# Two layers of a graph network: the sorted rows in four parts instead of three

### What does this kernel compute?

```python
h = relu(layernorm(x))
msg = h[src] @ W_msg.T + b_msg + edge_embed[edge_type]
x = x + gru(segment_sum(msg, dst), h)
h = relu(layernorm(x))
z = (1 + eps) * h + segment_sum(h[dst], src)
z = z @ W1.T + b1
x = x + relu(batchnorm(z)) @ W2.T + b2
```

### Which lines change?

The parts become 640, 640, 256 and 128 tiles (before: 896, 512 and 256). With the parts' blocks and rounding to 16 steps they have 47, 47, 23 and 15 chunks of sums (before: 63, 39 and 23). The first three are summed beside the picks at 4, 6 and 8 chunks per pair (before: the first two, at 4 and 6), in pairs 25 to 36, 44 to 51 and 52 to 54 (before: 32 to 47 and 48 to 54). The padding covers 4 x 98 blocks, not 3 x 98. In the set-up the digit work starts at turn 6, not 3, ScalarE clears PSUM banks before it clears Y, and VectorE makes `sblkE` and `skeyE` earlier. The loads of x for the end come in pieces of ten blocks.

```diff
-DIG_AT = 3
+DIG_AT = 6
-PASSES = (896, 512, 256)
-SUM_RATE = (4, 6)
+PASSES = (640, 640, 256, 128)
+SUM_RATE = (((PAIRS, 4),), ((PAIRS, 6),), ((PAIRS, 8),))
-XB = 5
+XB = 10
+XPIECES = 16 * -(-BLOCKS // XB)
...
-        s, n, rate = FIRST_C[z], SCHUNKS[z], SUM_RATE[z]
-        plan.append((a, a + 1, s, rate, rate))
...
+        at, s, end = max(a, at), FIRST_C[z], FIRST_C[z + 1]
+        for pairs, rate in SUM_RATE[z]:
+            full = min(pairs, (end - s) // rate)
...
             def fin_in(i, n=RSLOTS * XB):
-                for h in range(2):
...
+                for a in range(0, n, XB):
+                    w = min(XB, n - a)
...
-            zero_y(3 * SW, Y.shape[1])
-            act.wait_ge(S("fields_read"), 1)
-            act.wait_ge(S("loc_out"), 16)
-            zero_y(0, 3 * SW).then_inc(S("y_zero"), 1)
...
             for g in range(G):
                 nc.scalar.copy(bank(1 + g), zeros_b[:, :]).then_inc(S("agg_zero"), 1)
+
+            zero_y(3 * SW, Y.shape[1])
+            act.wait_ge(S("fields_read"), 1)
+            act.wait_ge(S("loc_out"), 16)
+            zero_y(0, 3 * SW).then_inc(S("y_zero"), 1)
...
+            tmp = fldi[2][:, 0:TILES]
+            vs.memset(sblkE[:, TILES:TILES + G], 0.0)
+            link(vs.tensor_scalar(tmp, srcI, 7, None, ALU.logical_shift_right))
+            link(vs.tensor_copy(sblkE[:, 0:TILES], tmp))
+            link(vs.tensor_scalar(tmp, srcI, P - 1, None, ALU.bitwise_and))
+            link(vs.tensor_copy(skeyE[:, :], tmp))
 
             dve.wait_ge(S("starts_ps_s"), 1)
...
             dve.wait_ge(S("picked"), GROUPS)
+            dve.wait_ge(S("sum_done"), (OV + 2) * GPC)
...
             pe.wait_ge(S("bank_clear"), TGROUPS + GPC)
+            pe.wait_ge(S("bank_free"), OV * GPC)
```

More of the change, by code:

```diff
@@ L101, in pick_phases @@
         a = -(-(-(-(TILES_BY[z] + BLOCKS) // CH)) // 2)
-        assert at <= a
         plan.append((at, a, None, 0, 0))
-        s, n, rate = FIRST_C[z], SCHUNKS[z], SUM_RATE[z]
-        plan.append((a, a + 1, s, rate, rate))
[L106 to L111, removed]
+        at, s, end = max(a, at), FIRST_C[z], FIRST_C[z + 1]
+        for pairs, rate in SUM_RATE[z]:
+            full = min(pairs, (end - s) // rate)
+            lone = int(s == FIRST_C[z])
+            if lone:
+                plan.append((at, at + 1, s, rate, rate))
+            plan.append((at + lone, at + full, s + lone * rate, rate, rate))
+            at, s = at + full, s + full * rate
+            if full < pairs and s < end:
+                plan.append((at, at + 1, s, end - s, rate))
+                at, s = at + 1, end
+        assert s == end
     assert at <= PAIRS
@@ L598, in fin_in @@
             def fin_in(i, n=RSLOTS * XB):
-                for h in range(2):
-                    sp.dma_start(H[:, ds(i * (RSLOTS * XB * F) + h * (n // 2 * F), n // 2 * F)].rearrange("p (b f) -> p b f", f=F),
-                                 x1v[:, ds(i * (RSLOTS * XB) + h * (n // 2), n // 2), :]).then_inc(S("fin_x"), 16)
+                for a in range(0, n, XB):
+                    w = min(XB, n - a)
+                    sp.dma_start(H[:, ds(i * (RSLOTS * XB * F) + a * F, w * F)].rearrange("p (b f) -> p b f", f=F),
+                                 x1v[:, ds(i * (RSLOTS * XB) + a, w), :]).then_inc(S("fin_x"), 16)
             sp.wait_ge(S("sum_done"), OV * GPC)
@@ L1158, in _ @@
             vs.tensor_copy(fld[1].bitcast(bf16)[:, 0:SW], LOC).then_inc(S("loc_ready"), 1)
+            tmp = fldi[2][:, 0:TILES]
[4 more added lines that the diff above has]
+            link(vs.tensor_copy(skeyE[:, :], tmp))
             dve.wait_ge(S("starts_ps_s"), 1)
             dve.wait_ge(S("fields_moved"), 8)
-            early = NPASS - 1
-            starts, firsts = fldi[1][:, 896:896 + NPASS * NBK], fld[1][:, 1200:1200 + NPASS * NBK]
+            early = 2
+            starts, firsts = fldi[1][:, 896:896 + NPASS * NBK], fld[1][:, 1300:1300 + NPASS * NBK]
             vs.tensor_copy(starts[:, 0:early * NBK], bank(7)[:, 256:256 + early * NBK])
-            link(vs.tensor_copy(starts[:, early * NBK:], bank(3)[:, 256:256 + NBK]))
+            link(vs.tensor_copy(starts[:, early * NBK:], bank(3)[:, 256:256 + (NPASS - early) * NBK]))
             link(vs.tensor_scalar(starts, starts, 7, None, ALU.logical_shift_right))
@@ L1188, in _ @@
             link(vs.tensor_tensor(lastv, lastv, low, ALU.bitwise_or))
[L1189 to L1194, removed]
             nc.vector.sem_inc(S("fields_read"), 1)
@@ L1264, in sum_blocks @@
             def sum_blocks():
-                tmp = digits.bitcast(bf16)[:, 0:SS * (BLOCKS - 1)].rearrange("p (s b) -> p s b", s=SS)
+                cuts = (0, SS // 2, SS)
                 vs.tensor_scalar(step_at, const("step"), float(P), None, ALU.mult)
@@ L1269, in sum_blocks @@
                 for z in range(NPASS):
-                    link(vs.tensor_tensor(tmp, step_at.unsqueeze(2).to_broadcast([P, SS, BLOCKS - 1]),
-                                          base_s[:, z, 1:BLOCKS].unsqueeze(1).to_broadcast([P, SS, BLOCKS - 1]), ALU.is_ge))
-                    link(vs.tensor_reduce(part_s, tmp, axis=AX.X, op=ALU.add))
+                    for a, b in zip(cuts, cuts[1:]):
+                        tmp = digits.bitcast(bf16)[:, 0:(b - a) * (BLOCKS - 1)].rearrange("p (s b) -> p s b", s=b - a)
+                        link(vs.tensor_tensor(tmp, step_at[:, a:b].unsqueeze(2).to_broadcast([P, b - a, BLOCKS - 1]),
+                                              base_s[:, z, 1:BLOCKS].unsqueeze(1).to_broadcast([P, b - a, BLOCKS - 1]),
+                                              ALU.is_ge))
+                        link(vs.tensor_reduce(part_s[:, a:b], tmp, axis=AX.X, op=ALU.add))
                     link(vs.tensor_tensor(bstep_s, bstep_s, part_s, ALU.add))
@@ L1443, in add_b2 @@
                 if r == 0:
-                    dve.wait_ge(S("fin_x"), i * 32 + 32)
+                    dve.wait_ge(S("fin_x"), XPIECES if isinstance(i, int) and i == FBODIES - 1 else i * 64 + 64)
                 w = XLAST if isinstance(i, int) and i == FBODIES - 1 else XB
@@ L1568, in _ @@
                     for z in range(NPASS):
-                        o = bank(7)[:, 256 + z * NBK:256 + (z + 1) * NBK] if z < NPASS - 1 else bank(3)[:, 256:256 + NBK]
+                        o = bank(7 if z < 2 else 3)[:, 256 + z % 2 * NBK:256 + (z % 2 + 1) * NBK]
                         m = mm(o, digits[0:DROWS, D_COL + z:D_COL + z + 1].to_broadcast([DROWS, P]),
```

### Where does the old version spend its time?

The page is one execution under the profiler, slowest core; times in us unless marked ns, Lnnn a source line. Parts: engine busy times, 40 slices in busy tenths (PEclk is TensorE's granted clock), DMA queues, the critical chain, the costliest instruction groups (busy, mean ns, idle before and its releaser), DMA issues.

```text
span 5927.5 us, 81761 instructions
## 1 busy us (share of the span) xinstructions
PE 3199.7 (54%) x17495; PEld 2613.2 (44%) x17496; DVE 2686.4 (45%) x4814; ACT 1607.8 (27%) x3268; POOL 3369.4 (57%) x3536
## 2 busy tenths in 40 slices
PE   4455555555555555555693333333344656667757
PEld 4344443444444444444472232232333656556656
DVE  6555555555555555655472011011001444445657
ACT  4322222222222222222343222222221212221137
POOL 0655555555555556665425666666666665665554
PEclk8555555555555556555696565555555887888889
DMA  4222222222222211111122222221222444444555
GB/s 137 79 60 59 60 59 58 59 58 59 60 58 59 60 56 43 42 43 41 33 79 74 70 72 73 70 72 68 74 71 95 154 150 149 151 154 164 179 182 187
DMA packets 316378, 514.30 MB, mean 87 GB/s; under 512 B 73398, under 2 KB 231785, under 8 KB 300237
## 3 DMA queue, kind: packets, MB, share of 16 engines
q1 hardware_dynamic: 209293, 286.59, 14.7%
q0 software_dynamic: 106944, 226.05, 12.1%
HBM read 331.72 MB, written 180.64 MB: 86 GB/s over the span
## 4 chain that ended last, share of the span: by engine, by line
issue 27%; another core or an unknown queue 25%; PE 19%; SPq 12%; DVE 6%; ACT 4%; DMA 2%; ACTq 2%; DVEq 1%; POOL 1%; POOLq 0%
PE ps L1763 6%; SPq L466 5%; PE ps L1748 5%; SPq L467 4%; PE ps L1617 2%; DMA rows_by_src<-sb_cf 2%; SPq L482 1%; PE ps L1787 1%; DVE sb_Y L1407 1%; ACT sb_ring L891 1%; ACTq L887 1%; PE ps L1760 1%; PE ps L1639 1%; DVE sb_blks L1214 1%
## 5 line engine op out<-in xcount | busy, mean ns | idle before, releaser
L678 POOL DMA_INDIRECT sb_ring<-msg_table,sb_idxslot x1664 | 1580.3, 950 | 1178.7 <-SPq L484 717.4
L708 POOL DMA_INDIRECT rows_by_src<-sb_ring,sb_idxslot x1664 | 1653.0, 993 | 974.4 <-issue 512.9
L1748 PE MATMUL ps<-sb_H,sb_oh 128*128 x3520 | 739.1, 371 | 1168.5 <-issue 688.6
L1748 PEld LDWEIGHTS ps<-sb_H,sb_oh 128*128 128x128 f32 x3520 | 630.6, 266 | 1270.2 <-issue 1268.6
L1617 PE MATMUL ps<-sb_ring,sb_oh 128*128 x3520 | 890.5, 430 | 461.3 <-SPq L480 308.8
L1617 PEld LDWEIGHTS ps<-sb_ring,sb_oh 128*128 128x128 f32 x3520 | 768.8, 319 | 533.0 <-issue 529.4
L807 ACT CAST sb_counts<-ps 54x512 bf16<-54x512 f32 x440 | 254.3, 578 | 1989.0 <-remote 1387.3
L1389 DVE TENSOR_SCALAR sb_oh<-sb_oh,sb_cf 128x512 f32<-128x512 bf16 x440 | 214.9, 501 | 1228.2 <-remote 936.3
L891 ACT COPY sb_ring<-ps 128x512 f32<-128x512 f32 x416 | 242.5, 583 | 1948.9 <-remote 1338.1
L1246 DVE TENSOR_TENSOR sb_Y<-sb_Y,ps 128x512 f32 x440 | 300.9, 684 | 701.4 <-remote 603.7
L1233 DVE TENSOR_TENSOR sb_ranked<-ps,sb_blk1h 128x396 f32<-128x396 f32 x416 | 236.1, 567 | 532.6 <-remote 382.8
(11 more groups left out here) (237 smaller groups left out, 3893.0 us busy)
## 6 DMA issues: line engine op xcount, KB each, us to landing
sb_stepE<-rows_by_src SPq DMA_DIRECT2D x114, 1088.0 KB
sb_oh<-step_targets SPq DMA_DIRECT2D x110, 512.0 KB
rows_by_src<-sb_cf SPq DMA_DIRECT2D x588, 68.0 KB
sb_ring<-msg_table,sb_idxslot POOLq DMA_INDIRECT x1664
rows_by_src<-sb_ring,sb_idxslot POOLq DMA_INDIRECT x1664
sb_ring<-rows_by_src SPq DMA_DIRECT2D x11, 1088.0 KB, 5.1
msg_table<-sb_oh SPq DMA_DIRECT2D x14, 448.0 KB, 3.2
sb_oh<-in_x SPq DMA_DIRECT2D x49, 128.0 KB, 2.1
```

Source lines behind the costliest of these rows:

```text
L678: pool.indirect_dma_start(out=ring[:, r * G + q, 0:F], out_offset=None, in_=table_d[:, :], in_offset=bass.IndirectOffsetOnAxis(ap=idxslot[ ...
L708: pool.indirect_dma_start(out=rows_d[:, :], out_offset=bass.IndirectOffsetOnAxis(ap=idxslot[:, h, g * G + q:g * G + q + 1], axis=0), in_=r ...
L1748: m = mm(picked_ps[:, ds(slot, P)], pick[g][:, q * P:(q + 1) * P], H[:, ds(off, P)], start=False, stop=True, skip_group_check=True)
```

### How fast was the old version?

| | before |
|---|---|
| time, median of 3 (us) | 5928.44 (5916.2 to 5930.6) |
| profiled execution: time / span (us) | 5929.83 / 5927.5 |
| PE, DVE, ACT, POOL busy (us) | 3199.7, 2686.4, 1607.8, 3369.4 |
| mean granted TensorE clock, share of full | 0.641 |
| data moved (MB) | 514.30 |

### Did it help?

The edit cost 0.97% of the run time.

The changed kernel takes 5986.77 us (median of 10 executions, 5966.1 to 6006.82), the kernel before 5928.53 us (median of 10): a ratio of 1.0097, 95% interval 1.0079 to 1.0116, so 58 us slower.

A forecast was written before the change was run, and what follows sets the result against it. Layer 0 was taken as bound by its chain of relays, the picks by the scatters. 5928 + 56 (layer 0) + 35 (picks) - 32 (end) - 3 (set-up) = 5984 us, range 5940 to 6025.

The forecast's parts named there:

- Layer 0, forecast 56 us more: Layer 0, bound by its chain of relays: the fourth part's 98 further pairs of padding tiles cost 98 x 0.57 = 56 us.
- The price of 0.57 us: Layer 0, per group of eight L1617 runs: 6.45 us with padding, 5.88 us without, the chain running through SyncE's padding lines.
- The strongest way to the other side: Layer 0 and picks: TensorE sets the pace, SyncE absorbs padding, denser sums cost nothing; about 5895 us; chance of faster 0.10.
- Picks, forecast 35 us more: Picks, paced by scatters: the sums' price beside them rises from 178 to 213 us.
- The pairs at four sums: Picks: 12 pairs at 51 us each, against 44 us without sums; together 84 us for the sums.
- the six-sum part: Picks: 8 pairs at 53.4 us each, against 44 us without sums; together 75 us for the sums.
- The three pairs at eight sums: Picks: some 18 us each for the sums, from 2.2 MB more at 183 GB/s (12 us) on top of 9.4, less overlap.
- End, forecast 32 us less: Behind the picks: 8 chunks fewer are summed; 32 us taken, between 30 by the bytes and 40 by the sums' pace.
- the choice of bound: Behind the picks: bytes (8 x 1.1 MB, queues at 286 GB/s) give 30 us less, the sums' pace 40 less.
- Set-up, forecast 3 us less: Set-up: gains about 3 us, as four VectorE operations move into a wait.

### Why was the prediction right, and which terms were off?

The main cause: a fourth part means 98 more pairs of padding writes, and SyncE issues each pair between two relays of layer 0 (a relay hands one gathered group of four tiles to TensorE and frees its slot). SyncE sets the pace there, so each padded relay takes about 0.55 us longer. With the fourth part's padding written whole by ScalarE's queue instead, in 15 writes, the kernel took 5924.51 us, against 5984.24 us for the changed kernel and 5921.67 us for the kernel before on the same chip. The other effects of the split, denser sums beside the picks (+49 us) and fewer sums behind them (-43 us), nearly cancel.

- **Layer 0, forecast 56 us more: right.** The step was that padding slows each relay and that 98 relays more would be padded. In the traces relays 304 to 384 go from 6.25 to 6.78 us, 98 x 0.53 = 52 us, and layer 0 was 53 us longer than with the padding on ScalarE's queue. The price of 0.57 us counted eight matmuls of the sums as one relay, but there are 440 such eights and 416 relays; counted by relays, the trace before gives 0.54 (6.79 against 6.25 us). Layer 0 is 64 us longer in the two profiled executions; the other 12 us are spread over the remaining relays and the stretch behind the last gather, and no run isolates them. With 98 further padding pairs alone, added to the kernel before, the time rose by 33 us on a chip whose padded relay costs 0.37 us more than a plain one. Single rows in place of whole tiles cost the same (ratios 1.0068 and 1.0065), so it is SyncE's work of issuing them, not the traffic. The 15 whole writes still cost when SyncE itself issued them: 5823.82 us, against 5792.11 for the kernel before on that chip.
- **The strongest way to the other side, that SyncE absorbs the padding: did not happen.** In the padded stretch SyncE waits 11 of 600 us, so it has no room to absorb any.
- **Picks, forecast 35 us more: the direction right, the size too small; 49 us measured.** The pairs at four sums came near (620 us, 612 forecast). The mis-sized term is the six-sum part. It was put at 53.4 us a pair, 427 us for eight pairs, from a stretch of the kernel before that starts with the part's first pair; it took 464 us. Its first pair alone, counted from its first one-hot on VectorE to the next pair's, took 86 us, the other seven 54 on average. In the kernel before that first pair took 63 us, right behind pairs with four sums; in the changed kernel it comes behind pairs without sums. Over the profiled executions of all kernels it took 55 to 63 us behind pairs with sums (three parts) and 74 to 88 us behind pairs without (four parts). The three pairs at eight sums took 175 us where 186 was forecast, and the pairs without sums 14 us less than before (1,377 against 1,391).
- **End, forecast 32 us less: 43 measured.** The step that failed is the choice of bound. It leaned on the bytes (30 us), but the sums kept their own pace: 23 chunks took 114.9 us before, 15 take 75.4, which is 5.0 us a chunk both times and 39.5 us less. The rest is a gap before them that shrank from 28.7 to 23.8 us.
- **Set-up, forecast 3 us less: nothing came of it.** VectorE's four operations did move into a wait, and TensorE's first counts of edge types start at 172.6 instead of 182.3 us. But the first relay waits for the padding at the ends of the parts, which has one more write: the first sum starts at 194.3 us, not 192.7. Without SyncE's writes for the fourth part it started at 187.4 us, against 193.2 in the changed kernel on the same chip. With the old parts and the new set-up order the ratio was 1.0004, interval 0.9989 to 1.0019.

That the forecast of 5984 us came within 3 us of 5986.77 us is partly luck, as the misses cancelled: the picks were put 14 us too low and the gain at the end 11 us too low.

The stall at a part's start lies on TensorE itself, as no wait for another engine shows. Rows of the timeline of TensorE in the changed kernel, in the first pair of the six-sum part (start, duration, instruction, idle time before it):

```profile
5208.47 1.05 PE L1773 MATMUL ps<-sb_stepE 128*128 128x128 f32 x8
...
5215.80 0.37 PE L1773 MATMUL ps<-sb_ranked,sb_stepE 128*128 128x128 f32 x1 [1.83 <-issue]
5217.90 0.37 PE L1773 MATMUL ps<-sb_ranked,sb_stepE 128*128 128x128 f32 x1 [1.73 <-issue]
5220.70 0.37 PE L1773 MATMUL ps<-sb_ranked,sb_stepE 128*128 128x128 f32 x1 [2.43 <-issue]
...
5237.95 1.05 PE L1773 MATMUL ps<-sb_ranked,sb_stepE 128*128 128x128 f32 x8
```

Eight of these take 1.05 us when they flow. From 5210 to 5231 us they come one at a time, 1.4 to 2.8 us apart, with no wait for any engine ("issue"), so some 20 us are lost before the part's sums are under way. No run took this stall away; that it makes up most of the 32 us by which this pair exceeds the others is read from the trace only.

### What carries over to other kernels?

A queue that does nothing but waits and small writes can be the bottleneck of a stage: look for the engine that waits least, and count its instructions per turn, since busy shares don't include them. A finer split shortens the tail, but every part brings fixed work, and its price is set by the engine that gets it; the fourth part's padding was worth 1% as 98 pairs of writes on the queue that relays, and nothing that could be measured as 15 whole writes on a queue with room. Read a part's first turn apart from its steady pace.

### What did the runs show of the hardware?

- SyncE at its limit: in the changed kernel, 2300 to 2700 us, it starts 3.3 instructions per us, against 1.0 with the fourth part's padding on ScalarE's queue, and 30% of that time goes to instructions of 0.5 us or more, their median 0.70 us; most instructions of the same lines take 0.02 to 0.33 us. The chain of waits in that stretch shows the same beat; pieces of it (start, duration, line):

```profile
2399.87 0.69 SPq L471
2400.57 0.71 issue
2401.27 0.69 SPq L471
2401.98 0.71 issue
...
2404.76 0.27 SPq L470
2405.06 0.15 SPq L470
...
2405.48 0.33 SPq L471
```

- TensorE's stall in the first pair of a part has the same step: the rows shown start 2.10 and 2.80 us apart, multiples of 0.70. It came where code ran for the first time: the part's first pair stands outside the loops of pairs. The Trainium skill, "Runtime: NRT & Kernel Launch", section "Instruction fetch mechanics", says that a taken branch to a target outside the fetched window has to fetch that page before execution goes on. The trace doesn't show that mechanism in this stall: TensorE's last branch before it is at 5201.1 us, the stall begins at 5210 us with matmuls at full pace just before it, and the queues that carry instructions move nothing from 5161.5 to 5234.5 us. So the reason stays open, for TensorE as for SyncE's loop.
- The price of padding differs by chip: 0.37 us per relay on one, where the kernel before took 5792 us, and 0.53 to 0.56 us in the runs where it took 5922 to 5929 us.
